# The last multiplication by C of a selective-scan stage, on VectorE in two halves instead of on GpSimd

## The chip, the cores and the metric

One core of one Trainium2 chip. The metric is the device time of one execution, in microseconds; the median of three runs is compared. The engines are TensorE (PE; PEld is its weight load), VectorE (DVE), ScalarE (ACT), GpSimd (POOL) and SyncE (SP, which issues DMAs).

## The reference, cut to what matters

The layer takes x of 2 x 32 x 32 x 128, normalises it, runs a bidirectional state-space scan over rows and over columns, and then a small attention and a mixture of eight experts. The change lies in the scan. For each of two parameter sets (columns, then rows) and both directions it computes, with 256 channels and 16 states per channel:

```
xi  = silu(conv(x @ in_w) + conv_b);  z = x @ in_w_z
dt  = softplus(...);  dA = exp(dt * A);  dBu = dt * xi * B
h_t = dA_t * h_(t-1) + dBu_t                 # along 32 positions, for 16 states
y_t = sum over the 16 states of  h_t * C_t   # the product with C, and its sum
y   = (y + xi * D) * silu(z)
out = y @ out_w
```

`t = x + fc(all four directions)`, then attention and the experts follow on t.

## The kernel before, in words

The scan stage has 16 units (2 parameter sets x 4 blocks of 512 positions x 2 directions). A unit has 8 steps: 2 halves of the channels (d) x 4 groups (g) of 4 states. So there are 128 steps, and one step is a tile of 128 channels x 2048 numbers (4 states x 512 positions) in one of six slots of `ring`.

A step goes through the engines like this:

- `times_b` writes u*B into the ring slot: VectorE does it for three steps of four (line 747, with u in PSUM as `u_ps`), GpSimd for the fourth (line 425).
- `exps` on ScalarE (line 590) writes the decays into PSUM (`da_ps`), four pieces per step.
- `scan` on VectorE (line 762) runs the recurrence in place, in two instructions of 1024 columns; each adds 1 to `scan_done`.
- `times_c` on GpSimd (line 434) multiplies the slot by `c_rep`, the group's C repeated over all partitions, in place, and adds 1 to `cmul_done`. One instruction per step, 2048 columns.
- `sum_states` on TensorE (line 1082) waits for `cmul_done`, and adds the four states of the slot into the PSUM bank `y_ps[d]` by four matmuls with the identity. The trace holds two records for each of these matmuls (eight for a step), as fp32 matmuls are listed twice here.
- After the four groups of a d, `gate` on VectorE (line 770) multiplies `y_ps[d]` by silu(z) into `ybuf`.
- After both d of the two directions, `fill_out` on TensorE (lines 1063 and 1066) multiplies `ybuf` by the output weights.

Each engine has its own queue in program order, written out by hand, and engines meet only at semaphores. GpSimd's loop is: for each step, `times_b` of the step three ahead when the step's number divides by four, `times_c`, and twice per unit the preparation `prep` of the next one (lines 411 to 417). TensorE's order sums the states three steps behind the loop (`LAG = 3`), so that the last three steps, 125 to 127, are summed after the loop, followed at once by `fill_out` of the last unit and the transposes of t (line 1131). VectorE's queue ends the stage with the scan of step 127 and `gate(15, 1)`, which waits for the sums of all 128 steps.

After the scan stage the kernel is one chain: `fill_out`, ScalarE's copy of it (line 579), transposes to tokens, normalisation, attention, routing; then GpSimd's 32 scatter transfers into `slot_rows` (line 477), the expert loop over 39 tiles, and the weighted sum into the output (line 973). GpSimd's instructions between `times_c` of the last step and the scatter are the constants of the sort (lines 446 to 460), written into a part of the C and B tiles, so they wait until the last product with C is done.

Of the kernel before, what the change touches and what calls it, by code (L numbers as in the profile page):

```python
# [5 lines left out]
ALU = mybir.AluOpType  # L6
# [22 lines left out]
UNITS = NV * NU  # L29
# [11 lines left out]
NSG = S // SG  # L41
WIDE = SG * CH
PAIR = 2 * CH
STEPS = UNITS * ND * NSG
RING = 6
LAG = 3

# [39 lines left out]
def by_dve(step):  # L89

    return step % 4 != 3


def dve_made(step):

    return step + 1 - (step + 1) // 4
# [9 lines left out]
def build(nc, x, mh, mv, fc_w, fc_b, afc_w, afc_b, score_w, Wr, br, ln_g, ln_b, W1, b1, W2, b2, out):  # L106
# [4 lines left out]
    with ExitStack() as ctx:  # L111
        def sb(name, shape, dt=F32):
            return ctx.enter_context(nc.sbuf_tensor(name, shape, dt))

        def sem(name):
            return ctx.enter_context(nc.semaphore(name))
# [39 lines left out]
        c_rep = sb("c_rep", [P, NSG, WIDE])  # L156
        ring = sb("ring", [P, RING, WIDE])
# [38 lines left out]
        s_c = [sem(f"s_crep{i}") for i in range(NSG)]  # L196
        exp_done, bu_dve, bu_pool = sem("exp_done"), sem("bu_dve"), sem("bu_pool")
        scan_done, cmul_done, sum_done = sem("scan_done"), sem("cmul_done"), sem("sum_done")
        skipped, y_done = sem("skipped"), sem("y_done")

        tail_pe, tail_act, tail_dve = sem("tail_pe"), sem("tail_act"), sem("tail_dve")
# [24 lines left out]
        small, at = zs[:, 0, :, :].rearrange("p a c -> p (a c)"), 0  # L226
# [137 lines left out]
        def _(pool):  # L364
# [42 lines left out]
            def prep(n):  # L407

                h = n % 2
                pool.wait_ge(ln_done, n + 1)  # L410
                pool.tensor_tensor(dt[:, h, :, :], dt[:, h, :, :], u[:, h, :, :], ALU.add).then_inc(dt_sum, 1)  # L411
                pool.wait_ge(dt_sum, n + 1)
                pool.wait_ge(xi_done, n + 1)
                pool.tensor_tensor(u[:, h, :, :], dt[:, h, :, :], xi[:, h, :, :], ALU.mult).then_inc(u_done, 1)  # L414
                pool.wait_ge(u_done, n + 1)
                first = L - 1 if n % 2 else 0
                pool.memset(dt[:, h, :, :].rearrange("p d (n t) -> p (d n) t", t=L)[:, :, first:first + 1],
                            FAR).then_inc(dt_ready, 1)

            def times_b(step):  # L420

                n, d, g = step // 8, step // NSG % ND, step % NSG
                pool.wait_ge(s_b[g], 16 * (n + 1))
                wait(pool, sum_done, step - RING + 1)
                pool.tensor_tensor(ring[:, step % RING, :].rearrange("p (s t) -> p s t", t=CH),  # L425
                                   u[:, n % 2, d, :].unsqueeze(1).to_broadcast([P, SG, CH]),
                                   b_rep[:, g, :].rearrange("p (s t) -> p s t", t=CH), ALU.mult).then_inc(bu_pool, 1)

            def times_c(step):

                n, g = step // 8, step % NSG
                pool.wait_ge(s_c[g], 16 * (n + 1))
                pool.wait_ge(scan_done, 2 * (step + 1))
                pool.tensor_tensor(ring[:, step % RING, :], ring[:, step % RING, :], c_rep[:, g, :],  # L434
                                   ALU.mult).then_inc(cmul_done, 1)

            prep(0)
            for step in range(STEPS):
                if step % 4 == 0:
                    times_b(step + 3)  # L440
                times_c(step)
                if step % 8 == 4 and step // 8 + 1 < UNITS:
                    prep(step // 8 + 1)

# [1 line left out]
                return pool.iota(to, pattern=pattern, base=base, channel_multiplier=channel,  # L446
                                 allow_small_or_imprecise_dtypes=True)

            pool.wait_ge(cmul_done, STEPS)
            pool.wait_ge(bu_pool, STEPS // 4)  # L450
            for c in range(2):
                counts(rows[c][:, :, C], [[P, NT]], T * c, 1).then_inc(dest_made, 1)
# [35 lines left out]
        def _(act):  # L488
# [80 lines left out]
            def empty_out(n):  # L569

                m, _, q = place(n)
                act.wait_ge(fill, FILL["out", n, 0])
                if m == 0:
                    b, first = q // 2, 16 * (q % 2)
                    to = tT.rearrange("p (b i j) -> p b j i", b=B, j=W)[:, b, first:first + NSEQ, :]
                    act.activation(to, work[:, :].rearrange("p (j i) -> p j i", i=L), ACT.Identity,
                                   bias=vec[:, ROW_FCB:ROW_FCB + 1]).then_inc(emptied, 1)
                else:
                    act.activation(tT[:, CH * q:CH * q + CH], work[:, :], ACT.Copy).then_inc(emptied, 1)
# [96 lines left out]
        def _(dve):  # L676
# [64 lines left out]
            def times_b(step):  # L741

                n, d, g = step // 8, step // NSG % ND, step % NSG
                dve.wait_ge(s_b[g], 16 * (n + 1))
                dve.wait_ge(u_copied, 2 * n + d + 1)
                wait(dve, sum_done, step - RING + 1)
                dve.tensor_tensor(ring[:, step % RING, :].rearrange("p (s t) -> p s t", t=CH),  # L747
                                  u_ps[:, :].unsqueeze(1).to_broadcast([P, SG, CH]),
                                  b_rep[:, g, :].rearrange("p (s t) -> p s t", t=CH), ALU.mult).then_inc(bu_dve, 1)

            def scan(step):

                if by_dve(step):
                    dve.wait_ge(bu_dve, dve_made(step))
                else:
                    dve.wait_ge(bu_pool, step // 4 + 1)
                for p in range(2):
                    dve.wait_ge(exp_done, 4 * step + 2 * p + 2)
                    a, h = da_ps[:, PAIR * p:PAIR * p + PAIR], ring[:, step % RING, PAIR * p:PAIR * p + PAIR]
                    if step // 8 % 2:  # L760
                        a, h = a[:, ::-1], h[:, ::-1]
                    dve.tensor_tensor_scan(h, a, h, 0.0, ALU.mult, ALU.add).then_inc(scan_done, 1)  # L762

            def gate(n, d):

                dve.wait_ge(sum_done, 8 * n + 4 * (d + 1))
                dve.wait_ge(zs_done, n // 2 + 1)
                if n % 2 == 0 and n:
                    dve.wait_ge(fill, FILL["out", n - 1, 0])
                dve.tensor_tensor(ybuf[:, n % 2, d, :], y_ps[d][:, :], zs[:, n // 2 % 2, d, :], ALU.mult).then_inc(y_done, 1)  # L770

            times_b(0)
            for n in range(UNITS):
                for j in range(8):
                    step = 8 * n + j
                    if step + 1 < STEPS and by_dve(step + 1):
                        times_b(step + 1)
                    if j == 2 and n:
                        gate(n - 1, 1)
                    if j == 6:  # L780
                        gate(n, 0)
                    scan(step)
            gate(UNITS - 1, 1)


# [191 lines left out]
        def _(pe):  # L977
# [52 lines left out]
            def fill_x(n, d):  # L1030

                m, back, q = place(n)
                wait(pe, emptied, FILL["x", n, d] - 1)
                for tap in range(TAPS):
                    ins = pe.matmul(work[:, :], w_conv[:, m, d, tap, :], tokens(m, back, q, tap), start=(tap == 0),  # L1035
                                    stop=(tap == TAPS - 1))
                ins.then_inc(fill, 1)

            def fill_z(n, d):
                m, _, q = place(n)  # L1040
                pe.wait_ge(emptied, FILL["z", n, d] - 1)
                pe.matmul(work[:, :], w_z[:, m, d, :], tokens(m, 0, q, TAPS - 1), start=True, stop=True).then_inc(fill, 1)
# [27 lines left out]
            def skip(n, d):  # L1070

                wait(pe, y_done, 2 * (n - 1) + d + 1)
                pe.wait_ge(skip_made, ND * (place(n)[0] + 1))
                pe.matmul(y_ps[d][:, :], w_skip[:, place(n)[0], d, :], xi[:, n % 2, d, :], start=True,
                          stop=False).then_inc(skipped, 1)

            def sum_states(step):

                d, g = step // NSG % ND, step % NSG
                pe.wait_ge(cmul_done, step + 1)  # L1080
                for i in range(SG):
                    ins = pe.matmul(y_ps[d][:, :], ident[:, :], ring[:, step % RING, CH * i:CH * i + CH], start=False,  # L1082
                                    stop=(SG * g + i == S - 1))
                ins.then_inc(sum_done, 1)
# [19 lines left out]
            for n in range(UNITS):  # L1104
                for j in range(8):
                    step = 8 * n + j
# [3 lines left out]
                    if j == 5:  # L1110
                        skip(n, 1)
                    if step >= LAG:
                        sum_states(step - LAG)
                    if j in (0, 1) and n % 2 and more:
# [7 lines left out]
                    if j in (6, 7) and n + 2 < UNITS:  # L1122
                        fill_x(n + 2, j - 6)
            for step in range(STEPS - LAG, STEPS):
                sum_states(step)
# [102 lines left out]
```

## Time and profile before

| | us |
|---|---|
| three runs | 1097.45, 1091.62, 1099.16 (median 1097.45) |
| the profiled execution: its own time | 1094.59 |
| its span, first to last instruction | 1092.6 |
| scan stage, up to the last gate | about 60 to 880 |

The profile is of one execution, whose time is its span and 2.0 us around it. Start times in the rows are microseconds from the span's start. An idle time in square brackets stands before the instructions of the row, with the engine and line that ended it.

### The profile page before, as it was taken

Reading aid. Unit: us, or ns where it says so; the run is one execution under the profiler, and the core shown is the slowest. Engines: PE = TensorE matmul, PEld = TensorE weight load, DVE = VectorE, ACT = ScalarE, POOL = GpSimd, SP = SyncE. Lnnn points to the kernel's source line nnn. Section 1 sums busy time; section 2 is a strip of 40 time slices with the busy share of each in tenths; the row PEclk is TensorE's granted clock in tenths of the full one; section 3 lists DMA queues with packets and bytes.
Section 4 is the critical chain, followed back from the end, with each engine's and each line's share of the span. In section 5 each row is a group of like instructions: output and inputs, shape, how many; then the busy total and the mean of one; then the engine's idle time right before and its main releaser. Section 6 shows DMA issues by size and latency. Waiting matters only on the chain.

```text
span 1092.6 us, 8788 instructions
## 1 busy us (share of the span) xinstructions
PE 862.2 (79%) x2435; PEld 404.6 (37%) x2435; DVE 920.1 (84%) x844; ACT 597.0 (55%) x970; POOL 876.9 (80%) x324
## 2 busy tenths in 40 slices
PE   5658988998898799889988988899887764008992
PEld 4213333433343243334333433333333334007992
DVE  6189999999999999999999999999999854605774
ACT  1465757584766657566757575665654333104551
POOL 3169999999999999999999999999999910372441
PEclk8879999999999999999999999999898886558996
DMA  3435456565565756564654526344543400012224
GB/s 86 168 145 192 151 191 170 217 168 197 161 234 169 211 194 164 193 182 193 173 201 148 197 114 230 131 179 182 208 192 126 124 1 1 25 51 54 64 62 130
DMA packets 58051, 163.31 MB, mean 149 GB/s; under 512 B 6548, under 2 KB 36644, under 8 KB 41620
## 3 DMA queue, kind: packets, MB, share of 16 engines
q1 hardware_dynamic: 55076, 158.03, 42.8%
q0 software_dynamic: 2272, 4.67, 1.3%
q8 instruction: 19, 0.31, 0.1%
q14 instruction: 28, 0.23, 0.1%
q10 hardware_dynamic: 656, 0.07, 0.0%
HBM read 147.00 MB, written 15.75 MB: 149 GB/s over the span
## 4 chain that ended last, share of the span: by engine, by line
DVE 36%; POOL 24%; issue 19%; PE 12%; ACT 6%; DMA 2%; DVEq 1%; SPq 0%; POOLq 0%; ACTq 0%
DVE ring L762 23%; POOL ring L434 13%; DVE ring L747 7%; POOL dt L411 3%; POOL ring L425 3%; PE da_ps L1177 3%; POOL slot_rows L477 3%; POOL u L414 3%; PE y_ps L1185 2%; PE work L1035 2%; ACT da_ps L590 1%; PE y_ps L1082 1%; ACT L537 1%; ACT L541 1%; ACT xi L537 1%
## 5 line engine op out<-in xcount | busy, mean ns | idle before, releaser
L434 POOL TENSOR_TENSOR ring<-ring,c_rep 128x2048 f32<-128x2048 f32 x128 | 577.0, 4531 | 27.1 <-DVE ring L762 27.0
L762 DVE TENSOR_TENSOR_SCAN ring<-da_ps,ring 128x1024 f32<-128x1024 f32 x256 | 570.5, 2269 | 5.3 <-ACT da_ps L590 5.3
L1082 PE MATMUL y_ps<-ring,ident 128*128 128x512 f32 x1024 | 485.6, 621 | 71.8 <-POOL ring L434 71.8
L590 ACT ACTIVATE da_ps<-dt,decay 128x512 f32<-128x512 f32 x512 | 330.1, 681 | 164.6 <-DVE ring L762 164.0
L1082 PEld LDWEIGHTS y_ps<-ring,ident 128*128 128x128 f32 x1024 | 197.3, 198 | 351.2 <-issue 233.2
L747 DVE TENSOR_TENSOR ring<-u_ps,b_rep 128x2048 f32<-128x2048 f32 x96 | 217.6, 2267 | 28.1 <-ACT u_ps L567 14.6
L1035 PE MATMUL work<-xpad,w_conv 128*128 128x512 f32 x256 | 128.2, 646 | 22.5 <-ACT xi L527 20.9
L425 POOL TENSOR_TENSOR ring<-u,b_rep 128x2048 f32<-128x2048 f32 x32 | 145.3, 4541 | 0.0
L672 ACT ACTIVATE ring<-da_ps,ring 128x128 f32<-128x128 f32 x156 | 44.6, 369 | 77.7 <-PE da_ps L1177 77.7
L1035 PEld LDWEIGHTS work<-xpad,w_conv 128*128 128x128 f32 x256 | 51.2, 205 | 95.8 <-issue 64.0
L483 POOL DMA_INDIRECT y_rows<-ring,idx_i x39 | 37.9, 973 | 54.2 <-DVE ring L956 53.7
L477 POOL DMA_INDIRECT slot_rows<-b_rep,slot_i x16 | 15.9, 992 | 68.4 <-issue 68.4
L411 POOL TENSOR_TENSOR dt<-dt,u 128x1024 f32<-128x1024 f32 x16 | 37.7, 2359 | 28.9 <-ACT u L561 28.9
L567 ACT ACTIVATE u_ps<-u 128x512 f32<-128x512 f32 x32 | 18.9, 590 | 59.7 <-POOL u L414 59.7
L1170 PE MATMUL da_ps<-ident,ring 128*128 128x128 f32 x39 | 11.2, 287 | 48.7 <-DMA ring<-slot_rows 48.7
L946 DVE TENSOR_SCALAR ring<-da_ps,vec 128x128 f32<-128x128 f32 x39 | 15.8, 405 | 40.1 <-PE da_ps L1170 40.0
L527 ACT ACTIVATE xi<-work,vec 128x512 f32<-128x512 f32 x32 | 21.8, 681 | 48.7 <-PE work L1035 48.7
L1048 PE MATMUL work<-xi,w_x 128*40 128x512 f32 x64 | 32.8, 638 | 18.3 <-ACT xi L537 18.2
L1177 PE MATMUL da_ps<-ring 128*128 128x128 f32 x312 | 45.6, 291 | 1.5
L1185 PE MATMUL y_ps<-ring 128*128 128x128 f32 x312 | 42.0, 278 | 0.3 <-ACT ring L672 0.3
L1177 PEld LDWEIGHTS da_ps<-ring 128*128 128x128 f32 x312 | 39.4, 198 | 6.5 <-DVE ring L946 5.9
L1185 PEld LDWEIGHTS y_ps<-ring 128*128 128x128 f32 x312 | 38.7, 195 | 0.5 <-ACT ring L672 0.5
(189 smaller groups left out, 656.9 us busy)
## 6 DMA issues: line engine op xcount, KB each, us to landing
b_rep<-bc_rows SPq DMA_DIRECT2D x64, 1024.0 KB, 4.8
c_rep<-bc_rows SPq DMA_DIRECT2D x64, 1024.0 KB, 4.8
slot_rows<-pad_row SPq DMA_DIRECT2D x8, 1096.5 KB, 12.0
ring<-slot_rows SPq DMA_DIRECT2D x39, 64.5 KB
xpad<-in_L_ffn_W_dram SPq DMA_DIRECT2D x1, 2048.0 KB, 11.2
c_rep<-y_rows SPq DMA_DIRECT2D x8, 256.0 KB, 5.1
bc_rows<-xdbl SPq DMA_DIRECT2D x16, 64.0 KB, 2.1
out_dram<-b_rep SPq DMA_DIRECT2D x4, 256.0 KB, 2.4
```

The source lines that it names most:

```text
L411: pool.tensor_tensor(dt[:, h, :, :], dt[:, h, :, :], u[:, h, :, :], ALU.add).then_inc(dt_sum, 1)
L425: pool.tensor_tensor(ring[:, step % RING, :].rearrange("p (s t) -> p s t", t=CH), u[:, n % 2, d, :].unsqueeze(1).to_broadcast([P, SG, CH]) ...
L434: pool.tensor_tensor(ring[:, step % RING, :], ring[:, step % RING, :], c_rep[:, g, :], ALU.mult).then_inc(cmul_done, 1)
L477: pool.indirect_dma_start(slots[:, :], bass.IndirectOffsetOnAxis(ap=slot_i[:, NT * c + n:NT * c + n + 1], axis=0), rows[c][:, n, :], None) ...
L590: act.activation(da_ps[:, CH * (2 * p + i):CH * (2 * p + i) + CH], dt[:, n % 2, d, :], ACT.Exp, scale=decay[:, place(n)[0], d, s:s + 1]).t ...
L672: act.activation(gel[:, k % 2, hb, :], bank[k % 2][:, P * hb:P * hb + P], ACT.Gelu, bias=b1_at[:, k % 3, hb:hb + 1]).then_inc(h_act, 1)
L747: dve.tensor_tensor(ring[:, step % RING, :].rearrange("p (s t) -> p s t", t=CH), u_ps[:, :].unsqueeze(1).to_broadcast([P, SG, CH]), b_rep[ ...
L762: dve.tensor_tensor_scan(h, a, h, 0.0, ALU.mult, ALU.add).then_inc(scan_done, 1)
L1035: ins = pe.matmul(work[:, :], w_conv[:, m, d, tap, :], tokens(m, back, q, tap), start=(tap == 0), stop=(tap == TAPS - 1))
L1082: ins = pe.matmul(y_ps[d][:, :], ident[:, :], ring[:, step % RING, CH * i:CH * i + CH], start=False, stop=(SG * g + i == S - 1))
L1177: ins = pe.matmul(bank[k % 2][:, P * hb:P * hb + P], w1_at[:, k % 3, P * hb:P * hb + P], xt_at[:, k % 3, :], start=True, stop=True)
L1185: ins = pe.matmul(bank[4 + k % 2][:, 0:C], gel[:, k % 2, hb, :], w2_at[:, k % 3, C * hb:C * hb + C], start=(hb == 0), stop=(hb == HB - 1))
```

## The change

Step 127 alone (the last `LAST = 1` of `STEPS = 128`) loses its `times_c` on GpSimd. VectorE, after the scan of that step, multiplies the same slot by the same C, as two instructions of 1024 columns, each adding 1 to a new semaphore `last_cmul`. TensorE's four matmuls of that step wait for the first half ahead of the first matmul and for the second half ahead of the third. GpSimd's constants wait for 127 products on GpSimd and both halves on VectorE.

```diff
+LAST = 1
...
+        last_cmul = sem("last_cmul")
...
                 if step % 4 == 0:
                     times_b(step + 3)
-                times_c(step)
+                if step < STEPS - LAST:
+                    times_c(step)
...
-            pool.wait_ge(cmul_done, STEPS)
+            pool.wait_ge(cmul_done, STEPS - LAST)
+            pool.wait_ge(last_cmul, 2 * LAST)
...
                     scan(step)
+            for step in range(STEPS - LAST, STEPS):
+                dve.wait_ge(s_c[step % NSG], 16 * UNITS)
+                dve.wait_ge(scan_done, 2 * (step + 1))
+                for p in range(2):
+                    at = slice(PAIR * p, PAIR * p + PAIR)
+                    dve.tensor_tensor(ring[:, step % RING, at], ring[:, step % RING, at], c_rep[:, step % NSG, at],
+                                      ALU.mult).then_inc(last_cmul, 1)
             gate(UNITS - 1, 1)
...
-                pe.wait_ge(cmul_done, step + 1)
+                if step < STEPS - LAST:
+                    pe.wait_ge(cmul_done, step + 1)
                 for i in range(SG):
+                    if step >= STEPS - LAST and i % 2 == 0:
+                        pe.wait_ge(last_cmul, 2 * (step - STEPS + LAST) + i // 2 + 1)
                     ins = pe.matmul(y_ps[d][:, :], ident[:, :], ring[:, step % RING, CH * i:CH * i + CH], start=False,
                                     stop=(SG * g + i == S - 1))
```

On VectorE, at the end of the scan stage, the queue was (scan is listed as SCALAR_TENSOR_TENSOR here; the four scans are steps 126 and 127):

```order
L762 SCALAR_TENSOR_TENSOR ring<-da_ps,ring 128x1024 [waits exp_done,bu_dve]
L762 SCALAR_TENSOR_TENSOR ring<-da_ps,ring 128x1024 [waits exp_done]
L762 SCALAR_TENSOR_TENSOR ring<-da_ps,ring 128x1024 [waits exp_done,bu_pool]
L762 SCALAR_TENSOR_TENSOR ring<-da_ps,ring 128x1024 [waits exp_done]
L770 TENSOR_TENSOR ybuf<-y_ps,zs 128x512 [waits zs_done,sum_done]
L814 TENSOR_TENSOR b_rep<-b_rep,da_ps 128x512 [waits tail_pe,s_again]
```

and the same place of VectorE's queue is now (line numbers of the changed file):

```order
L767 SCALAR_TENSOR_TENSOR ring<-da_ps,ring 128x1024 [waits exp_done,bu_dve]
L767 SCALAR_TENSOR_TENSOR ring<-da_ps,ring 128x1024 [waits exp_done]
L767 SCALAR_TENSOR_TENSOR ring<-da_ps,ring 128x1024 [waits exp_done,bu_pool]
L767 SCALAR_TENSOR_TENSOR ring<-da_ps,ring 128x1024 [waits exp_done]
L793 TENSOR_TENSOR ring<-ring,c_rep 128x1024 [waits scan_done,s_crep3]
L793 TENSOR_TENSOR ring<-ring,c_rep 128x1024
L775 TENSOR_TENSOR ybuf<-y_ps,zs 128x512 [waits zs_done,sum_done]
L826 TENSOR_TENSOR b_rep<-b_rep,da_ps 128x512 [waits tail_pe,s_again]
```

Two multiplications have come in between the last scan and the last gate. On TensorE the sums of steps 126 and 127 and what follows them were:

```order
L1082 MATMUL y_ps<-ring,ident 128x512 [waits cmul_done]
L1082 MATMUL y_ps<-ring,ident 128x512 x3
L1082 MATMUL y_ps<-ring,ident 128x512 [waits cmul_done]
L1082 MATMUL y_ps<-ring,ident 128x512 x3
L1063 MATMUL work<-tT_sb,ident 128x512 [waits y_done,emptied]
```

and are now:

```order
L1097 MATMUL y_ps<-ring,ident 128x512 [waits cmul_done]
L1097 MATMUL y_ps<-ring,ident 128x512 x3
L1097 MATMUL y_ps<-ring,ident 128x512 [waits last_cmul]
L1097 MATMUL y_ps<-ring,ident 128x512
L1097 MATMUL y_ps<-ring,ident 128x512 [waits last_cmul]
L1097 MATMUL y_ps<-ring,ident 128x512
L1075 MATMUL work<-tT_sb,ident 128x512 [waits y_done,emptied]
```

The matmuls stand in the same order; only the semaphore of the last four is another.

## Rows read from the trace of the kernel before

**Rows 1.** The page's first part: busy us, share of the span, instructions
```profile
PE 862.2 (79%) x2435; PEld 404.6 (37%) x2435; DVE 920.1 (84%) x844; ACT 597.0 (55%) x970; POOL 876.9 (80%) x324
```
**Rows 2.** The page's costliest groups (busy us, mean ns, idle before): the C products
```profile
L434 POOL TENSOR_TENSOR ring<-ring,c_rep 128x2048 f32<-128x2048 f32 x128 | 577.0, 4531 | 27.1 <-DVE ring L762 27.0
```
**Rows 3.** Chain of work that ended last, 855 to 888: start us, us, what
```profile
862.00 4.50 POOL ring L434
...
866.63 4.27 POOL ring L434
...
871.11 4.52 POOL ring L434
...
875.67 3.71 PE y_ps L1082 x8
...
879.41 0.70 DVE ybuf L770
...
880.24 1.10 PE work L1063 x2
881.34 3.43 PE work L1066 x8
```
**Rows 4.** Timeline of POOL, 862 to 887: start us, us, what
```profile
857.53 18.08 POOL L434 TENSOR_TENSOR ring<-ring,c_rep 128x2048 f32<-128x2048 f32 x4
...
876.86 1.62 POOL L446 IOTA c_rep<- 128x128 f32 x5
```
**Rows 5.** Timeline of DVE, 862 to 887
```profile
862.03 8.82 DVE L762 TENSOR_TENSOR_SCAN ring<-da_ps,ring 128x1024 f32<-128x1024 f32 x4
879.41 0.69 DVE L770 TENSOR_TENSOR ybuf<-y_ps,zs 128x512 f32<-128x512 f32 x1 [8.56 <-PE y_ps L1082]
```
**Rows 6.** Timeline of PE, 862 to 887
```profile
862.08 13.24 PE L1082 MATMUL y_ps<-ring,ident 128*128 128x512 f32 x24 [5.26 <-POOL ring L434]
875.67 3.70 PE L1082 MATMUL y_ps<-ring,ident 128*128 128x512 f32 x8 [0.34 <-POOL ring L434]
```
**Rows 7.** Timeline of PEld, 860 to 880: weight loads, one per matmul record
```profile
862.08 0.50 PEld L1082 LDWEIGHTS y_ps<-ring,ident 128*128 128x128 f32 x2 [6.08 <-POOL ring L434]
...
866.51 0.34 PEld L1082 LDWEIGHTS y_ps<-ring,ident 128*128 128x128 f32 x1 [0.52 <-issue]
867.37 0.26 PEld L1082 LDWEIGHTS y_ps<-ring,ident 128*128 128x128 f32 x1 [0.52 <-issue]
...
870.88 0.19 PEld L1082 LDWEIGHTS y_ps<-ring,ident 128*128 128x128 f32 x1 [0.24 <-issue]
871.30 0.19 PEld L1082 LDWEIGHTS y_ps<-ring,ident 128*128 128x128 f32 x1 [0.24 <-POOL ring L434]
...
874.31 0.19 PEld L1082 LDWEIGHTS y_ps<-ring,ident 128*128 128x128 f32 x1 [0.24 <-issue]
```
**Rows 8.** Windows of 1 us: length, then busy us (instructions) of PE, PEld, DVE, ACT, POOL; granted clock
```profile
861.00:862.00 1.00, 0.00 (x0) 0.00 (x0) 1.00 (x2) 0.44 (x1) 1.00 (x2) 0.50 1.07 293
...
866.00:867.00 1.00, 1.00 (x2) 0.34 (x1) 1.00 (x2) 0.48 (x1) 0.87 (x2) 0.50 0.00 0
867.00:868.00 1.00, 1.00 (x3) 0.39 (x2) 1.00 (x1) 0.82 (x2) 1.00 (x1) 0.75 0.00 0
868.00:869.00 1.00, 1.00 (x4) 0.44 (x3) 1.00 (x2) 0.00 (x0) 1.00 (x1) 1.00 0.00 0
```
**Rows 9.** Groups of DVE by form, whole span: products of 1024 and 2048 columns
```profile
L747 DVE TENSOR_TENSOR ring<-u_ps,b_rep 128x2048 f32<-128x2048 f32 x96 | 217.6, 2267 | 28.1 <-ACT u_ps L567 14.6 <-issue 13.5
...
L879 DVE TENSOR_TENSOR xi<-xi,lower 128x1024 f32<-128x1024 f32 x1 | 1.2, 1224 | 0.0
```
**Rows 10.** Line 434 in 855 to 885: duration ns min/median/max, first and last start
```profile
L434 POOL TENSOR_TENSOR ring<-ring,c_rep x4: 4497/4504/4529, 857.5 to 871.1; 128x2048 f32<-128x2048 f32 x4
```
**Rows 11.** Chain of work that ended last, 800 to 960, behind the scan stage
```profile
937.83 0.80 PE y_ps L1162 x2
...
942.33 1.19 POOL slot_rows L477
```
**Rows 12.** The same chain, 960 to the end
```profile
982.02 2.40 DMA slot_rows<-c_rep,slot_i
...
1083.46 5.60 DVE b_rep L973 x21
```

## The prediction, made before the changed kernel ran

> **What bounds the kernel now.** I read the page first, then the chain of waits around the end of the scan stage, then the timelines of the engines there. On the page three engines are busy 79 to 84% of the span [rows 1]; that is an average over the scan stage and a long chain behind it, and says nothing about one step. GpSimd's product with C takes 4.53 us, 128 times [rows 2]; the change takes away one of the 128. What it is worth is read where that one stands.
>
> The chain at the end of the stage [rows 3] shows GpSimd's products of steps 125, 126 and 127 one behind the other, then eight records of TensorE for the sum of step 127, the last gate, and `fill_out`. The reader is to see that the last product (871.11, 4.52 us) lies on the chain in full: GpSimd runs four products without a pause from 857.53 to 875.61 [rows 4], while VectorE has finished its last scan at 862.03 + 8.82 = 870.85 and then stands idle 8.56 us until the gate at 879.41 [rows 5]. So VectorE is free, and could have the product ready earlier.
>
> But the chain names only the last releaser. TensorE's own timeline says how long it really waited: 0.34 us ahead of the sum of step 127 [rows 6]. Up to 875.32 (862.08 + 13.24) it was at work on the sums of steps 124 to 126. It was behind for a reason that can be seen: it came out of 5.26 us of idling [rows 6] with the granted clock at 0.50 (1.2 GHz), and got the full clock (2.4 GHz) back between 867 and 868 [rows 8]. At the lower level a record takes 867.37 - 866.51 = 0.86 us, at the full one (874.31 - 871.30) / 7 = 0.43 us [rows 7]. So the sum of step 124 took till 867.9, that of step 125 from there till 871.3, and that of step 126 began with the weight load at 871.30, 0.17 us behind the end of its product on GpSimd. From there TensorE, and not the product of step 127, was all but the bound.
>
> **The change part by part.** The sum is made against the profiled execution: 1094.59 us, a span of 1092.6 and 2.0 around it. It lies 2.9 below the median of the three runs, 1097.45; I carry the difference over to the median.
>
> GpSimd loses one product: 4.52 us from 871.11 to 875.63 [rows 3]. What it then waits for is the new semaphore; behind that wait stand the sort's constants, which ended at 876.86 + 1.62 = 878.48 [rows 4]. They now start about 2 us earlier, and their first user on VectorE comes some 60 us later, before the routing matmuls at 937.83; the scatter starts at 942.33 [rows 11]. Worth nothing.
>
> VectorE gains two products of 128 x 1024, SBUF times SBUF. The nearest row is exactly this form: 1224 ns at line 879; the wide product of line 747, with one operand in PSUM, gives half of 2267, or 1134 ns [rows 9]. I take 1.22. From 870.87 the halves end at 872.1 and 873.3. Behind them VectorE has only the gate, which waits for TensorE, so their cost is hidden by the 8.56 us of idle [rows 5].
>
> TensorE's eight records of step 127 now find both halves done. The sum of step 126 cannot start earlier, since its product still comes from GpSimd at 871.13. So step 127 follows step 126 with no gap: its first load at 874.31 + 0.43 = 874.74, 2.4 us after the worst time of the first half with the 0.26 us delay below, and its fifth at 876.45, 2.9 us after the second half. Its end moves from 875.67 + 3.70 = 879.37 to 875.32 + 8 x 0.43 = 878.75: the 0.34 us of waiting and 0.27 us of starting up again [rows 6] are what is won, 0.6 us together. The split in halves buys nothing more, as neither half is late.
>
> Everything behind the gate is one chain to the end: `fill_out` at 880.24 [rows 3], routing at 937.83 and the scatter at 942.33 [rows 11], the transfers at 982.02 and the final sum at 1083.46 [rows 12]. No row there waits for anything that did not pass through the gate, so the 0.6 us is kept: 1094.59 - 0.6 = 1094.0 for this execution, and 1097.45 - 0.6 = 1096.8 against the median.
>
> Bounds of the gain. It hangs on when TensorE gets its clock back. If that is 1.4 us later, all eight records of step 124 run at 0.86: step 124 ends at 868.9, 125 at 872.4, 126 at 875.8, past 875.67, and nothing waits for the last product: gain 0. If the clock comes early enough, TensorE waits for GpSimd at 871.13, sums step 126 in 3.70, and step 127 in 3.43, ending at 878.3: gain 1.1. The 0.6 lies between, and is what the profiled execution itself gives.
>
> One thing the trace of before does not show: a product of VectorE with both inputs in SBUF beside a product of GpSimd. All of VectorE's work in the stage has one input in PSUM (`da_ps`, `u_ps`, `y_ps`), and GpSimd's four last products take 4497 to 4529 ns, three of them beside scans and one beside an idle VectorE [rows 10]: scans do not slow them. The new first half would start at 870.87, while step 126 on GpSimd runs to 871.13. If one holds up the other, either VectorE starts 0.26 us late, which costs nothing (slack 2.4), or GpSimd's last 0.26 us stand still until VectorE's halves are through (the slower rival below). Bounds: 0 to 2.5 us on GpSimd; I take 0, since VectorE comes second.
> The Trainium skill has a rule for just this ("SBUF — State Buffer", section "Who interferes with whom"): a VectorE instruction with two SBUF inputs contends with a GpSimd instruction that reads SBUF, and whichever started first keeps the shared ports for its whole length while the other stands still. It speaks against this placement, but by it GpSimd, which started 4.2 us earlier, keeps the ports; the halves would end at 872.4 and 873.6, and the time would be the 1094.0 of the sum. In the other order the rule would give the slower rival. No row of before shows such a pair.
>
> **The rivals.**
>
> 1. Nothing is won: TensorE is behind anyway. For it: it waited only 0.34 us [rows 6]. Against: in this execution it did wait. Time 1094.6, or 1097.4 against the median. It decides from a clock that returns about 1.4 us later.
> 2. The larger gain: TensorE caught up. 1094.59 - 1.1 = 1093.5, or 1096.4. It needs a clock that returns about a microsecond or more earlier than 867.5.
> 3. The reading by the chain: the last product ends at 873.3 instead of 875.63, so 2.3 us are won, 1092.3 or 1095.1. For it: rows 3 taken alone. Against: the sum of step 126 occupies TensorE until 874.6 even at full clock.
> 4. Slower: GpSimd's step 126 is held up by VectorE's halves. If it ends only at 873.6 (873.33 and its last 0.26), TensorE starts step 126 there and step 127 ends at 873.6 + 3.70 + 3.43 = 880.7, against 879.37: 1.4 us slower, 1096.0 or 1098.8. If it gets through between the halves, at 872.35, the end is 879.5, 0.1 slower. It decides from an end of step 126 later than 872.2, 1.1 us after the present one. For it: two inputs in SBUF; against: GpSimd is first.
>
> **How the numbers follow.** Chances: the forecast (a gain of 0.3 to 0.9 us) 0.55; nothing won 0.18; the larger gain 0.14; the reading by the chain 0.03; slower 0.10. The predicted time is 1096.8. All cases lie between 2.3 us faster and 1.4 us slower than before, within 0.3% of the time; what widens the range is that runs of one kernel lie between 1091.62 and 1099.16. Moved by -1.1 and +1.4, that is 1090.5 to 1100.6; I give 1091.0 to 1100.0. About 1% is what a measurement of this kernel can tell from no change. No case reaches it, and the whole product removed, 4.52 us, would be 0.4%: within 1% 0.97, and 0.015 on each side for medians that differ by chance.
>
> **What would show it.** Right: two VectorE products of about 1.22 us behind the last scan, done before 874; TensorE's records of steps 126 and 127 without idle time between them; the gate about 0.6 us earlier relative to the end of GpSimd's step 126 (now 879.41 - 871.13 = 8.28 us, then about 7.6); GpSimd's constants done before 877. Wrong: a gap on TensorE ahead of step 127, a GpSimd product of step 126 longer than 4.6 us, halves longer than 2.4 us each, or a gate that is 2 us or more nearer to step 126.

## The result, and the profile after

Over 20 runs each, the changed kernel takes 1094.5 us in the median (1092.27 to 1097.43) and the kernel before 1098.8 (1091.23 to 1101.69). The ratio is 0.9968 with a 95% interval of [0.9954, 0.9982]: 0.32% faster, 3.5 us, between 2.0 and 5.1. That is a small gain, but about six times the 0.6 us of the sum. The profiled execution of the changed kernel took 1096.03 us, with a span of 1094.0. It is longer than that of before, as its last scan ends 2.9 us later (873.74 against 870.85), in a stretch that the change does not touch; so stretches are compared below, and not whole executions.

At the place of the change, the timeline of VectorE in the changed kernel (start us, us, what; it answers to [rows 5]):

```profile
864.92 8.82 DVE L767 TENSOR_TENSOR_SCAN ring<-da_ps,ring 128x1024 f32<-128x1024 f32 x4
873.84 2.43 DVE L793 TENSOR_TENSOR ring<-ring,c_rep 128x1024 f32<-128x1024 f32 x2
881.27 0.69 DVE L775 TENSOR_TENSOR ybuf<-y_ps,zs 128x512 f32<-128x512 f32 x1 [5.01 <-PE y_ps L1097]
```

The last scan ends at 873.74, the two halves follow and end at 876.27, and the gate waits 5.01 us for TensorE. From the end of the last scan to the gate it is 7.53 us, where it was 879.41 - 870.85 = 8.56. The timelines of TensorE and GpSimd (they answer to [rows 4, 6]):

```profile
864.98 16.25 PE L1097 MATMUL y_ps<-ring,ident 128*128 128x512 f32 x32 [5.26 <-POOL ring L437]
```

```profile
860.43 13.62 POOL L437 TENSOR_TENSOR ring<-ring,c_rep 128x2048 f32<-128x2048 f32 x3
876.40 0.17 POOL L450 IOTA b_rep<- 128x16 f32 x1 [2.35 <-issue]
```

TensorE now sums the steps 124 to 127 in one run of 32 records, with no gap; it was 24, a gap of 0.34 us, and 8. GpSimd does three products, and starts its constants 2.35 us after the last of them. So the place looks as the prediction described it, and gains 1.03 us, not 3.5. The first profile of before does not say where the rest is: from the gate to the first scatter (942.33) it shows 62.92 us, the changed kernel 62.93.

### The profile page after: what moved, and what is told of

Same layout as the page of the kernel before. It is cut to its first block, busy times and chain, and to the rows that moved or that the text cites. A ratio compares the mean times of both kernels' runs of the same rounds, so it can differ in the third digit from the quotient of the medians.

```text
span 1094.0 us, 8789 instructions
## 1 busy us (share of the span) xinstructions
PE 863.2 (79%) x2435; PEld 404.6 (37%) x2435; DVE 922.0 (84%) x846; ACT 596.7 (55%) x970; POOL 872.1 (80%) x323
## 4 chain that ended last, share of the span: by engine, by line
DVE 33%; POOL 23%; PE 18%; issue 17%; ACT 5%; DMA 2%; DVEq 1%; SPq 0%; POOLq 0%; ACTq 0%
DVE ring L767 21%; POOL ring L437 11%; DVE ring L752 7%; PE y_ps L1097 6%; PE work L1047 3%; POOL dt L414 3%; POOL slot_rows L482 3%; POOL u L417 3%; POOL ring L428 3%; PE da_ps L1192 2%; PE y_ps L1200 2%; ACT da_ps L595 1%; ACT L542 1%; PE da_ps L995 1%; ACT L546 1%
## 5 line engine op out<-in xcount | busy, mean ns | idle before, releaser
L1047 PEld LDWEIGHTS work<-xpad,w_conv 128*128 128x128 f32 x256 | 50.8, 204 | 94.9 <-issue 63.2
```

## The experiments

Theory A was the sum of the prediction: the gate comes some 0.6 to 1.1 us earlier, and that is all. Its rivals were B, that the whole gain lies at the place of the change, and later C, that an earlier gate also changes the clock at which a later stage runs, against D, that it does not. All timed kernels ran beside the kernel before on the same chip.

**The kernel before once more** (`e1_before_again`, no edit).

> The kernel before, unchanged. The profile of before shown so far was of an execution of 1094.59 us, while 20 runs of it had a median of 1098.8. Theory A (the change gains 0.6 to 1.1 us at the last gate and nothing else): the profile of a typical run of before, near 1098.8, has the same distance from the end of the last scan to the last gate, 8.2 to 9.0 us (8.56 in the first profile), and what makes it longer lies elsewhere: in the stretch up to the last scan (870.85 there) or behind the gate (213.2 us there). Rival B (the change gains 3.5 us at the place that it touches): the distance from the last scan to the gate is 10.5 us or more in a typical run of before, because TensorE is at half clock for the sums of steps 125 to 127. Against itself the time is within 0.2%.

1098.87 us over 12 runs, ratio to before 1.0002 [0.9982, 1.0022]. Its profiled execution took 1098.59 us and so was a longer one than that of before. B fell: the gate stands 8.57 us behind the last scan (881.14, scan end 872.57), as in the first profile. TensorE's sum of step 127 in this run of before:

```profile
877.40 3.70 PE L1082 MATMUL y_ps<-ring,ident 128*128 128x512 f32 x8 [0.77 <-POOL ring L434]
```

TensorE waited 0.77 us here, against 0.34 in the first profile; with the 0.27 us of starting up again that is 1.04, about the 1.03 that the changed kernel gains at the gate. Yet 65.62 us pass from the gate to the first scatter, 2.7 more than in the first profile. The chain of work that ended last in this run of before shows where (start us, us, what):

```profile
881.14 0.70 DVE ybuf L770
...
920.93 3.66 PE da_ps L1131 x16
...
925.26 7.01 PE u_ps L1158 x32
...
946.76 1.19 POOL slot_rows L477
```

and the same chain in the changed kernel:

```profile
881.27 0.70 DVE ybuf L775
...
920.70 3.61 PE da_ps L1146 x16
...
924.99 4.72 PE u_ps L1173 x32
...
944.20 1.19 POOL slot_rows L482
```

The 16 routing matmuls (line 1158, 32 records of 8 columns, which stand ahead of those at 937.83 that the prediction calls by that name) take 7.01 us in the one and 4.72 in the other. That is 2.3 of the 2.7 us. The other 0.4 come earlier: 32 records of line 1151 take 5.12 us instead of 4.47, as the clock falls to 0.50 some 2.0 us after their start in this run of before and some 2.9 us in the changed kernel, and the transposes begin 39.79 us behind the gate instead of 39.43. The reader is to see the granted clock beside the routing matmuls, in windows of 3 us (length, busy us and instructions of PE, PEld, DVE, ACT, POOL, then the clock; the last two numbers are of DMAs): first this run of before, then the changed kernel.

```profile
920.00:923.00 3.00, 2.07 (x10) 2.04 (x11) 1.93 (x8) 3.00 (x8) 0.00 (x0) 0.50 0.00 0
923.00:926.00 3.00, 2.31 (x12) 1.91 (x10) 0.00 (x0) 2.90 (x6) 0.00 (x0) 0.50 0.02 5
926.00:929.00 3.00, 3.00 (x16) 3.00 (x15) 0.00 (x0) 0.51 (x1) 0.00 (x0) 0.50 0.00 0
```

```profile
920.00:923.00 3.00, 2.30 (x11) 2.27 (x12) 1.70 (x7) 3.00 (x9) 0.00 (x0) 0.50 0.00 0
923.00:926.00 3.00, 2.31 (x16) 1.96 (x15) 0.00 (x0) 2.96 (x5) 0.00 (x0) 0.81 0.03 5
926.00:929.00 3.00, 3.00 (x23) 3.00 (x22) 0.00 (x0) 0.24 (x1) 0.00 (x0) 0.76 0.00 0
```

In both TensorE idles some 12 us before the transposes and comes to them at half clock. In the changed kernel the full clock returns about 924, as the transposes end, and the routing matmuls use it; in this run of before it does not return at all before they are done. This is where theory C comes from.

**The changed kernel once more** (`e2_after_again`, no edit).

> The changed kernel, unchanged. Both theories: 0.25 to 0.4% faster than before, if the measured 0.32% belongs to the code and not to one chip. Theory A: from the end of the last scan to the last gate 7.5 to 8.0 us (7.53 in its first profile), no idle time on TensorE between the sums of steps 126 and 127, and the rest of the 3.5 us in stretches that the change does not touch. Rival B: the same 7.5 to 8.0 us here, but 10.5 or more in the run of before.

1094.5 us over 12 runs, ratio 0.9976 [0.9956, 0.9996]. Last scan to gate 7.54 us (873.60 to 881.14), gate to scatter 62.90, routing matmuls 4.71. Its gate stands at the same moment, 881.14, as in the longer run of before, and from there it is 2.7 us faster to the scatter: that part of the gain lies behind the gate.

**Halves on GpSimd** (`e3_pool_halves`): the split without the move.

```diff
                 if step < STEPS - LAST:
                     times_c(step)
+                else:
+                    for p in range(2):
+                        at = slice(PAIR * p, PAIR * p + PAIR)
+                        pool.wait_ge(s_c[step % NSG], 16 * UNITS)
+                        pool.wait_ge(scan_done, 2 * step + p + 1)
+                        pool.tensor_tensor(ring[:, step % RING, at], ring[:, step % RING, at],
+                                           c_rep[:, step % NSG, at], ALU.mult).then_inc(last_cmul, 1)
...
-            for step in range(STEPS - LAST, STEPS):
...
```

> GpSimd keeps the product of step 127, but does it in two halves, and TensorE waits for each half as in the changed kernel; VectorE gets nothing. Theory A (TensorE follows step 126 with step 127 in one run): the first half is done 2.3 us behind step 126, before TensorE is through with step 126 (3.4 us or more), the second 4.6 us behind it, before it is wanted at 5.1: the gate comes 7.5 to 8.0 us behind the last scan, as with VectorE, and the time is within 0.1% of the changed kernel. Rival B' (relieving GpSimd or letting VectorE work is what helps): the gate comes 8.5 us behind the last scan and the time is that of the kernel before, 0.3% slower than the changed one.

1095.02 us, ratio 0.9976 [0.9956, 0.9996], as the changed kernel. Its timelines of GpSimd, TensorE and VectorE:

```profile
872.16 4.65 POOL L451 TENSOR_TENSOR ring<-ring,c_rep 128x1024 f32<-128x1024 f32 x2
```

```profile
863.14 16.65 PE L1097 MATMUL y_ps<-ring,ident 128*128 128x512 f32 x32 [5.25 <-POOL ring L437]
```

```profile
879.83 0.69 DVE L782 TENSOR_TENSOR ybuf<-y_ps,zs 128x512 f32<-128x512 f32 x1 [7.92 <-PE y_ps L1097]
```

GpSimd's halves take 4.65 us, longer than the one product, and yet TensorE runs through 32 records without a gap and the gate comes 7.92 us behind the last scan. So what the change needs is that TensorE never waits for step 127, and either way of getting there is enough. Relieving GpSimd adds nothing that these runs can tell: where the clock came back at the same moment (5.4 us, see the table below), the gate stands 7.96 us behind the last scan with the product on VectorE.

**One product on VectorE** (`e4_dve_whole`): the move without the split.

```diff
-                for p in range(2):
-                    at = slice(PAIR * p, PAIR * p + PAIR)
-                    dve.tensor_tensor(ring[:, step % RING, at], ring[:, step % RING, at], c_rep[:, step % NSG, at],
-                                      ALU.mult).then_inc(last_cmul, 1)
+                dve.tensor_tensor(ring[:, step % RING, :], ring[:, step % RING, :], c_rep[:, step % NSG, :],
+                                  ALU.mult).then_inc(last_cmul, 2)
```

> VectorE does the product of step 127 in one instruction of 2048 columns instead of two. Theory A: it ends 2.3 us behind the last scan, at least 1 us before TensorE wants it: last scan to gate 7.5 to 8.0 us, the time within 0.1% of the changed kernel; the halves are worth nothing. Rival (the halves matter): TensorE waits for it, and the gate comes 1.2 us later than in the changed kernel.

1093.44 us, ratio 0.9967 [0.9947, 0.9987]. Last scan to gate 7.53 us (872.28 to 879.81), gate to scatter 62.93, routing matmuls 4.73. The halves are worth nothing, as TensorE takes up step 127 about 1 us after the one product is done.

**The routing stage moved by itself** (`e5_after_late17`, `e6_after_late34`, `e7_before_late21`): extra VectorE work on a spare tile, ahead of the statistics for the routing. It leaves everything up to the gate alone. The diff shows 1.7 us on the changed kernel; the columns are (1024, 1024, 736) for 3.4 us, and (1024, 640) for 2.1 us on the kernel before.

```diff
                 link_all(half)
+            spare = xi[:, 0, :, :].rearrange("p a c -> p (a c)")
+            for cols in (1024, 384):
+                link(dve.tensor_tensor(spare[:, 0:cols], spare[:, 0:cols], spare[:, 0:cols], ALU.max))

             stats(range(half, NT))
```

> The changed kernel with two extra VectorE instructions (1024 and 384 columns on a spare tile, about 1.7 us together) between the attention and the statistics ahead of the routing, so that the transposes of the normalised tokens and the routing matmuls start 1.7 us later; nothing else is touched. Theory C (of the 3.5 us, 1 us comes at the gate and some 2.3 to 2.7 from the routing matmuls, which run at full clock only when their burst falls well to the chip's moments of changing the clock, as it does in the changed kernel and does not in most runs of before): the routing matmuls take about 7.0 us instead of 4.7, the clock stays at 0.50 through them, and the time is 1.7 + 2.3 = 4.0 us above the changed kernel, about 1098.5. Rival D (the routing stage has no part in it, a delay costs what it takes): 1.7 us above, about 1096.2, routing matmuls 4.7.

> The same with 3.4 us of extra VectorE work (1024, 1024 and 736 columns) at the same place. [...] Rival D: 3.4 us above the changed kernel as well, but twice as far as the kernel with 1.7.

> The kernel before with 2.1 us of extra VectorE work (1024 and 640 columns) at the same place. [...] Rival D: 2.1 us above before, 0.2%, routing matmuls at 7.0 us in most runs.

C wants the routing matmuls of the changed kernel at about 7.0 us with 1.7 us of delay and back at 4.4 to 4.8 with 3.4, where it gives the same time as D, and those of before at 4.7 us with 2.1, at a time within 0.1% of before.

TensorE's timelines: the changed kernel 1.7 us late,

```profile
920.96 3.65 PE L1149 MATMUL da_ps<-ident,b_rep 128*128 128x128 f32 x16 [13.81 <-DVE b_rep L819]
925.30 7.00 PE L1176 MATMUL u_ps<-wr_sb,c_rep 128*128 128x8 f32 x32 [0.69 <-ACT c_rep L640]
```

the changed kernel 3.4 us late,

```profile
923.11 3.65 PE L1149 MATMUL da_ps<-ident,b_rep 128*128 128x128 f32 x16 [15.44 <-DVE b_rep L819]
927.44 4.36 PE L1176 MATMUL u_ps<-wr_sb,c_rep 128*128 128x8 f32 x32 [0.69 <-ACT c_rep L640]
```

and the kernel before 2.1 us late:

```profile
924.23 3.57 PE L1134 MATMUL da_ps<-ident,b_rep 128*128 128x128 f32 x16 [14.08 <-DVE b_rep L807]
928.48 4.74 PE L1161 MATMUL u_ps<-wr_sb,c_rep 128*128 128x8 f32 x32 [0.69 <-ACT c_rep L635]
```

D fell, by these profiles, one for each form. A delay of 1.7 us brings the routing matmuls of the changed kernel to 7.00 us, twice that delay brings them back to 4.36, and 2.1 us bring those of before to 4.74, in a run whose clock had come back as early in the last sums (4.5 us after TensorE took up step 124) as in the longer run above (4.6). The granted clock in windows from 920 (same columns as above): with 1.7 us it stays at 0.50, with 3.4 it rises.

```profile
926.00:930.00 4.00, 4.00 (x20) 4.00 (x21) 0.00 (x0) 0.55 (x1) 0.00 (x0) 0.50 0.00 0
```

```profile
926.00:930.00 4.00, 3.31 (x27) 2.91 (x25) 0.00 (x0) 2.60 (x4) 0.00 (x0) 0.88 0.00 0
```

In times: 1098.49 us, ratio to before 1.0021 [1.0000, 1.0042], for 1.7 us; 1099.0, 1.0020 [1.0000, 1.0041], for 3.4; 1098.91, 1.0016 [0.9996, 1.0037], for before with 2.1. The first two lean to C: half the delay costs about as much as the whole, where D has 1.7 us between them. But each interval is about 2 us wide to either side, so the times alone do not part C from D. The third does not either, as its interval holds both no change and the 0.19% of D. What speaks for C is the profiles: from the gate to the first scatter, the changed kernel takes 67.11 us with 1.7 us of delay and 66.10 with 3.4.

**Keeping TensorE at work** (`e8_after_warm`, `e9_after_warm10`): eight, then ten matmuls into a free bank ahead of the transposes. Their result is not used.

```diff
+            for i in range(8):
+                pe.matmul(work[:, :], ident[:, :], tT[:, CH * (i % 4):CH * (i % 4) + CH], start=True, stop=True)
             turn_normal(range(4), xn_tok, NT // 2)
```

> The changed kernel with eight matmuls of 512 columns on TensorE in its idle time ahead of the transposes for the routing; their result goes into a free PSUM bank and is not used. Theory C: they bring the clock to 1.00 before the transposes, whose 16 then take 1.9 us instead of 3.6, and the routing matmuls 4.4 or less instead of 4.7: the time is 2 us below the changed kernel, about 1092.5, if they end in time; if they run at half clock throughout, 16 records of 0.86 us end about 2 us too late, and the time is unchanged. Rival D: no change, or slower by what the eight matmuls reach into the transposes.

> The changed kernel with ten such matmuls instead of eight. With eight the clock rose at 914.5, but TensorE idled 2.35 us ahead of the transposes and the clock fell 0.1 us into them. Theory C: with ten the idle time is about 0.6 us, the clock stays at 1.00, the 16 transposes take 1.9 to 2.2 us instead of 3.6 and the routing matmuls 4.4 or less, 1.5 to 2.2 us below the changed kernel: about 1092.5. Rival: the clock falls as before, or the matmuls reach into the transposes, and the time is that of the changed kernel or up to 1 us above.

1095.42 us, ratio 0.9982 [0.9957, 1.0006], for eight, and 1095.33, 0.9978 [0.9958, 0.9998], for ten: no better than the changed kernel. With eight the clock fell again at 921.3, as the transposes began behind 2.35 us of idle. With ten it stayed at 1.00 through the transposes, but the chain behind shows that they are not what it waits for (start us, us, what):

```profile
919.73 3.19 ACT b_rep L651 x8
922.91 1.93 ACT c_rep L640 x4
...
924.89 4.64 PE u_ps L1175 x32
```

ScalarE's normalisation and copies set the start of the routing matmuls, and these take 4.64 us with the clock at full until about 927.5. So theory C's 1.5 to 2.2 us were not there, and its 4.4 us or less for the routing matmuls did not come either. Full clock early in this stage gives next to nothing beyond the 4.7 us that the changed kernel has in its profiles anyway. No form here is faster than the changed kernel by more than the noise.

**More profiles** (`e10_before_third`, `e11_after_third`, `e12_before_fourth`, no edits).

> The kernel before, a third profile. Theory C: a run of some 1098 us or more has routing matmuls of about 7.0 us and 65 to 66 us from the gate to the first scatter, one of 1095 or less has 4.4 to 4.8 and about 63; the distance from the last scan to the gate is 8.5 us in both. Rival D: no such link.

> The changed kernel again, on the same chip and beside the same runs of before as the kernel with ten matmuls. Theory C: 0.2 to 0.4% below before, routing matmuls 4.4 to 4.8 us, 62.6 to 63 us from the gate to the first scatter, 7.5 to 8.0 from the last scan to the gate. Rival D: 1 us (0.1%) below before, whatever the routing matmuls take.

> The kernel before, a fourth profile, with the same expectations as the third: at 1098 or more, routing matmuls of about 7.0 us; at 1095 or less, 4.4 to 4.8; 8.5 us from the last scan to the gate in both.

| profile of | run, us | clock back, us after the first sum of step 124 | last scan to gate | gate to scatter | routing matmuls |
|---|---|---|---|---|---|
| before, first | 1094.59 | 5.4 | 8.56 | 62.92 | 4.76 |
| before, e1 | 1098.59 | 4.6 | 8.57 | 65.62 | 6.99 |
| before, e10 | 1095.38 | 5.4 | 8.56 | 62.92 | 4.78 |
| before, e12 | 1091.26 | 6.0 | 8.56 | 62.68 | 4.39 |
| changed, first | 1096.03 | 4.5 | 7.53 | 62.93 | 4.71 |
| changed, e2 | 1096.19 | 4.5 | 7.54 | 62.90 | 4.70 |
| changed, e11 | 1095.89 | 4.5 | 7.54 | 62.91 | 4.74 |
| halves on GpSimd, e3 | 1092.84 | 5.4 | 7.92 | 62.64 | 4.35 |
| one product on VectorE, e4 | 1094.46 | 4.5 | 7.53 | 62.93 | 4.72 |

(Each column is a difference of two starts or ends in the timelines, the last one TensorE's busy time; the third is from the granted clock in windows of 0.2 or 0.4 us, to about 0.1.) In all nine, 62.6 to 62.9 us from gate to scatter go with routing matmuls of 4.4 to 4.8 us, and 65.6 with 7.0; but only one of the nine, e1, is of a run above 1098, as neither of the two new profiles of before was. The gate distance of before is the same in all four.

One measure puts these profiles and the delayed ones in order: how long after that return of the clock the transposes begin. It is 50.8 to 51.4 us in the eight rows with routing matmuls of 4.4 to 4.8 us, 52.5 in e1 (6.99 us) and 52.6 in the changed kernel with 1.7 us of delay (7.00), and 54.2 and 54.7 in the two other delayed kernels (4.36 and 4.74). Where the kernel before and the changed one stand at the same place, the matmuls take the same time. So it is the position of the stage against the clock that decides, and not what either kernel does there.

The time of the changed kernel beside these runs is 1093.74 us, ratio 0.9974 [0.9954, 0.9993].

## Why the prediction was right and where it was wrong

Its direction, its class and its range held: 1094.5 lies in 1091.0 to 1100.0 and within 1% of before. The range held by its width, which came from the spread of single runs; the measured 3.5 us (2.0 to 5.1) lies above the 2.3 of the largest gain that any case had. The gain of 0.6 us behind the 1096.8 was too small, by one step above all.

- *The chain's last releaser is not the price.* Held. TensorE was behind, step 127 now follows step 126 without a gap, and the 2.3 us of rival 3 never came. Halves on GpSimd, with 4.65 us for the product, gained as much.
- *GpSimd's relief and VectorE's work cost and bring nothing.* Held: the halves end 5.0 us before the gate, and GpSimd's constants move without effect. The split buys nothing either, as said.
- *0.6 us at the gate.* The mechanism held; the size depends on the clock, as the bounds said. Where the clock came back 5.4 us into the sums, as in the first profile of before, the distance is 7.92 (the halves on GpSimd) and 7.96 us in the two delayed forms of the changed kernel: 0.6 less than 8.56, the sum's own number. Where it came back after 4.5, it is 7.53: 1.03 less, rival 2. Where it came back after 6.0, as in e12, some 0.3 us would be left (an estimate: the sums took 16.25 us at 4.5 and 16.65 at 5.4 without a wait, so about 16.95 at 6.0, against the 17.28 of e12). I took the one profiled execution as typical; the three of the changed kernel all had the early return.
- *"Everything behind the gate is one chain to the end [...] so the 0.6 us is kept."* This step failed. The chain is one, but its length depends on when it starts: with the early return of the clock, the routing matmuls take 7.0 us behind the old gate and 4.7 behind the new one, and gate to scatter is 65.6 against 62.9. That is 2.7 us more, 2.3 in the routing matmuls and 0.4 ahead of them; with the 1.0 it makes the 3.7 us by which the longer run of before takes longer from the last scan to the scatter (946.76 - 872.57 = 74.19 us) than the changed kernel (944.20 - 873.74 = 70.46). Where the clock came back after 5.4, the same stretch is 71.48 in the first profile of before and 70.56 with the halves on GpSimd, whose sums run as in the changed kernel: 0.9 less, 0.6 at the gate and 0.3 behind it. None of the four rivals held this step to be in doubt.
- *The starting profile.* The profiled execution was one of the shorter ones of before (1094.59, where 14 of the 20 runs beside the first result were above 1098 and none of the changed kernel's 20; in two later sets 3 of its 24 were). I carried its gain over to the median, though nothing said that the two differ only by chance. The profile of such a run was the one thing that showed the cause.
- *The slower rival.* Did not come: GpSimd's step 126 takes 4.53 us beside VectorE's first half. The overlap is 0.21 us (873.84 to 874.05). The first half starts 0.10 us after the scan and takes 1.29 us where the second takes 1.21, so VectorE lost 0.2 us at most and GpSimd none. The Trainium skill's rule on the shared ports ("SBUF — State Buffer", section "Who interferes with whom") names the one that starts first as the one that keeps them. The trace agrees on who gives way.

```profile
L793 DVE TENSOR_TENSOR ring<-ring,c_rep x2: 1212/1251/1290, 873.8 to 875.1; 128x1024 f32<-128x1024 f32 x2
```

The row is the duration of the halves (min/median/max, ns) in the changed kernel.

What stays open: why the clock comes back 4.5 or 4.6 us into the sums in some executions and 5.4 or 6.0 in others, and so how many runs of before pay for the routing. That the runs above 1098 are the ones with 7.0 us is shown for one profile and only argued for the others from their times. If the 14 of 20 are such runs, 0.7 x 3.7 + 0.3 x 0.9 gives 2.9 us for the median gain, an estimate inside the measured 2.0 to 5.1. Nor is the whole time accounted for: in the nine profiles the last scan ends between 870.10 and 873.74, and from the first scatter to the end it is 148.2 to 150.3 us, both in stretches that the change leaves alone. Of the 3.7 us by which the span of e1 is longer than that of the first profile of before, 2.7 lie between gate and scatter and 1.7 ahead of the end of the last scan, and 0.7 come back behind the scatter. The three profiles of the changed kernel have the latest scans of the nine (873.6 to 873.7); whether that is chance is not shown. And the share of runs above 1098 is not the same in every set: beside the delayed kernels it is 15 of 35 for before, with a median of 1097.09, so the gain in a median depends on the sample.

## What to carry to other kernels

Before pricing a step on the chain, look at how long its consumer really waited for it; the last releaser of a busy engine was worth only that wait and its restart here (0.34 + 0.27 us, or 0.77 + 0.27). When a stage is moved, ask of every later burst of matmuls behind an idle TensorE at which clock it will run, for a shift of one microsecond may cost or give back more than itself. And where runs of a kernel fall into groups, profile one of each before carrying a difference over to the median: one profile shows one group.

## What the runs showed of the hardware that was not expected

A delay can cost less when it is longer: 1.7 us more ahead of the routing stage made its matmuls 7.00 us long at a granted clock of 0.50, 3.4 us more made them 4.36, and from the gate to the scatter the longer delay took 1.0 us less (66.10 against 67.11). The transposes ahead of them, 3.5 to 3.7 us of work behind 12 to 15.4 us of idle, are about the same length in all profiles without the extra matmuls; what differs is whether the full clock returns as they end. The same kernel before had the clock back 4.6, 5.4 and 6.0 us into the same sums. The Trainium skill says of the clock gate that its rhythm runs freely and does not start with the kernel ("TensorE: Matmul & The Clock Gate", section "What's actually happening"). The traces agree with it.
